# Second attention: keys and queries made partly in the expert loop, partly between its units, and values one unit later

**Profile.** The page is one execution under the profiler, slowest core; times in us unless marked ns, Lnnn a source line. Parts: engine busy times, 40 slices in busy tenths (PEclk is TensorE's granted clock), DMA queues, the critical chain, the costliest instruction groups (busy, mean ns, idle before and its releaser), DMA issues.

```text
span 1196.9 us, 16071 instructions
## 1 busy us (share of the span) xinstructions
PE 1127.7 (94%) x5356; PEld 838.7 (70%) x5356; DVE 861.6 (72%) x1546; ACT 684.9 (57%) x844; POOL 326.2 (27%) x233
## 2 busy tenths in 40 slices
PE   5999999999999999999999999999999989967767
PEld 3677777777777777777777777777777667644546
DVE  6776667777777777776667677777777766779878
ACT  3555565556555555555665656565556555455655
POOL 5333343211111111111112211112111234466531
PEclk9999999999999999999999999999999999979878
DMA  6000000000000000000000000000000000000001
GB/s 170 21 21 26 7 1 1 1 1 0 0 0 0 0 0 0 0 0 0 0 0 0 0 0 0 0 0 1 1 1 1 1 1 1 1 1 1 1 1 36
DMA packets 8974, 8.75 MB, mean 7 GB/s; under 512 B 3011, under 2 KB 7686, under 8 KB 8838
## 3 DMA queue, kind: packets, MB, share of 16 engines
q1 hardware_dynamic: 4758, 6.40, 1.7%
q10 hardware_dynamic: 4176, 1.84, 0.6%
HBM read 7.19 MB, written 1.05 MB: 7 GB/s over the span
## 4 chain that ended last, share of the span: by engine, by line
PE 81%; DVE 12%; ACT 2%; issue 2%; DMA 1%; POOL 1%; DVEq 0%; ACTq 0%; POOLq 0%
PE ps L1254 21%; PE ps L1256 21%; PE ps L1255 21%; PE ps L1282 10%; PE ps L1525 2%; DVE max_part L908 2%; DVE gmax L1154 1%; DVE p_lo L923 1%; DVE x_centred L869 1%; PE ps L1261 1%; DVE tile_stats L850 1%; DVE gsum L1161 1%; DMA ctxT<-in_ctxT_dram 1%; PE ps L1288 1%; PE ps L1689 1%
## 5 line engine op out<-in xcount | busy, mean ns | idle before, releaser
L603 ACT ACTIVATE p_hi<-ps 128x1024 fp32r<-128x1024 f32 x256 | 263.1, 1028 | 361.8 <-PE ps L1256 361.8
L908 DVE TENSOR_REDUCE max_part<-ps 128x1 f32<-128x512 f32 x512 | 337.4, 686 | 85.5 <-PE ps L1282 85.4
L487 POOL TENSOR_TENSOR p_lo<-p_full,p_hi 128x1024 fp32r<-128x1024 f32 x64 | 152.0, 2395 | 598.1 <-ACT p_full L609 598.1
L609 ACT ACTIVATE p_full<-ps 128x1024 f32<-128x1024 f32 x256 | 260.9, 1019 | 0.0
L923 DVE TENSOR_TENSOR p_lo<-p_full,p_hi 128x1024 fp32r<-128x1024 f32 x192 | 234.2, 1220 | 1.0
L1282 PE MATMUL ps<-ctxT_hi,q_hi 96*128 96x512 f32 x512 | 205.8, 412 | 3.4 <-DVE max_part L908 3.0
L1254 PE MATMUL ps<-q_hi,ctxT_hi 100*128 100x512 f32 x512 | 205.6, 401 | 0.9 <-DVE q_hi L918 0.9
L1254 PE MATMUL ps<-p_hi,ctx_hi 128*97 128x512 f32 x512 | 204.7, 400 | 1.5 <-POOL p_lo L487 0.9
L1256 PE MATMUL ps<-q_hi,ctxT_lo 100*128 100x512 f32 x512 | 202.1, 395 | 0.0
L1255 PE MATMUL ps<-q_lo,ctxT_hi 100*128 100x512 f32 x512 | 201.7, 394 | 0.0
L1256 PE MATMUL ps<-p_hi,ctx_lo 128*97 128x512 f32 x512 | 201.5, 394 | 0.0
(11 more groups left out here) (248 smaller groups left out, 1267.4 us busy)
## 6 DMA issues: line engine op xcount, KB each, us to landing
weight_stage<-in_w_dram SPq DMA_DIRECT2D x3, 576.0 KB, 3.4
x_tok<-in_x_dram ACTq DMA_DIRECT2D x4, 256.0 KB, 6.3
out_dram<-x_tok SPq DMA_DIRECT2D x4, 256.0 KB, 2.3
ctx_k<-in_ctx_dram ACTq DMA_DIRECT2D x1, 768.0 KB, 15.1
ctxT<-in_ctxT_dram SPq DMA_DIRECT2D x1, 768.0 KB, 9.4
wq0T<-in_wq_dram SPq DMA_DIRECT2D x1, 512.0 KB, 3.9
wo<-in_wo_dram SPq DMA_DIRECT2D x1, 512.0 KB, 11.3
wk0T<-in_wk_dram SPq DMA_DIRECT2D x1, 384.0 KB, 5.3
```

The costliest lines, as they stand in the source:

```text
L487: pool.tensor_tensor(p_lo[:, j % 4, :], p_f[:, j % 2, :], f32(p_hi[:, j % 4, :]), ALU.subtract).then_inc(pl_pool_done, 1)
L603: nc.scalar.activation(p_hi[:, j % 4, :], src, ACT.Exp, scale=SCORE0).then_inc(ph_done, 1)
L609: nc.scalar.activation(p_f[:, j % 2, :], src, ACT.Exp, scale=SCORE0).then_inc(pf_done, 1)
L908: nc.vector.reduce_max(mx_part[:, k // NC, k % NC:k % NC + 1], ps[:, max_bank(k, first), :], axis=AX).then_inc(mx_read, 1)
```

**Starting point.**

| | us |
|---|---|
| median of 3 runs | 1198.83 (1198.25 to 1201.56) |
| profiled execution, its own time | 1198.66 |
| its span in the profile | 1196.9 |
| PE, DVE, ACT, POOL busy in the span | 1127.7, 861.6, 684.9, 326.2 |
| last expert output product begins | 1043.61 |
| first scores of the second attention begin | 1056.23 |

**Computes.**

```python
x = x + xattn0(layernorm(x), ctx)          # 8 heads over all 2048 tokens
x = x + experts(layernorm(x))              # 16 experts and a shared one
x = x + xattn1(layernorm(x), ctx)          # below
x = x + ternary_ffn(layernorm(x))

def xattn1(x, y, ...):                     # B=32 batches, N=64, M=64, 16 heads of 8
    q = (x @ Wq + bq).reshape(B, N, 16, 8)
    k = (y @ Wk + bk).reshape(B, M, 16, 8)
    v = (y @ Wv + bv).reshape(B, M, 16, 8)
    attn = softmax(einsum('bnhd,bmhd->bhnm', q, k) / sqrt(8))
    out = einsum('bhnm,bmhd->bnhd', attn, v).reshape(B, N, 128)
    return relu(out @ W1 + b1) @ W2 + b2
```

**Change tried.** Keys and queries of the first chunk are made in the expert loop (K_AT, LN3_TURN, Q1_AT give the steps), and unit 0's scores are issued in its last steps. The rest of keys, turns, queries and of the last chunk's normalisation is spread over units 0 to 9. The keys are masked by ScalarE straight from PSUM, where before ScalarE copied them and VectorE or GpSimd masked them. The values of a unit come one unit after the turn of its probabilities, with four single buffers for the turned ones. kT1 and qT1 get places in SBUF that are free earlier. The diff, cut to its core:

```diff
+        pT1 = [xc[:, n * G1:(n + 1) * G1, :].rearrange("p g q -> p (g q)") for n in range(3)] + [neg_part[:]]
...
+        def turned_units(u):
+            return [u - U1_LAG] if U1_LAG <= u < NU + U1_LAG else []
         def values_units(u):
-            return [0, 1] if u == U1_LAG else [u - U1_LAG] if u > U1_LAG + 1 else []
+            return [u - U1_LAG - 1] if u > U1_LAG else []
...
+        K_AT = (24, 35)
+        LN3_TURN = (27, 36)
+        Q1_AT = (30,)
+        K_BANK = (7, 6, 4, 7)
...
-        LN3_AT = FT + 5
+        LN3_AT = (FT + 5, 2 * FT + 5, 3 * FT + 6)
...
...
+            def k1_out(n, part):
+                act.wait_ge(kT_done, n + 1)
+                for j in range(part * HP // 2, (part + 1) * HP // 2):
+                    nc.scalar.activation(batches(kT1, n)[:, :, j, :], by_batch(K_BANK[n]), ACT.Copy,
+                                         scale=mask_pair[:, j:j + 1]).then_inc(k_masked, 1)
...
+                if u - 1 in LN3_TURN:
+                    ln_high(3, LN3_TURN.index(u - 1))
+                if u - 1 in Q1_AT:
+                    q1_out(Q1_AT.index(u - 1))
+                if u in (K_AT[0] + 1, K_AT[0] + 2):
+                    k1_out(0, u - K_AT[0] - 1)
+                if u == U + 1:
+                    load_function(ACT.Exp)
+                    k1_out(1, 0)
...
+                for v in turned_units(u):
+                    turn_out(v)
+                if u == 7:
+                    ln_high(3, 3)
+                if u == 9:
+                    q1_out(3)
+                if u < NU:
                     exp1(u)
+                if u == 0:
+                    k1_out(1, 1)
+                    q1_out(1)
+                if u in (1, 2):
+                    k1_out(2, u - 1)
+                if u == 1:
+                    ln_high(3, 2)
+                if u == 3:
+                    q1_out(2)
+                if u in (4, 5):
+                    k1_out(3, u - 4)
...
-            add_back(0, NC - 1, 6 + (NC - 1) % 2)
-            ln_scale(3, NC - 1)
-            for n in range(NC):
-                ln_low(3, n)
-            for j in range(HP):
-                nc.vector.tensor_scalar(batches(kT1, 0)[:, :, j, :], act_f[:, 0].rearrange("p (b m) -> p b m", m=M),
-                                        mask_pair[:, j:j + 1], None, ALU.mult).then_inc(k0_masked, 1)
+                if u - 1 == LN3_TURN[0]:
+                    ln_low(3, 0)
...
             for u in range(NU + U1_LAG):
+                if u == 2:
+                    ln_low(3, 2)
+                if u == 3:
+                    ln_scale(3, 3)
+                if u == 7:
+                    ln_low(3, 3)
                 if u < NU:
                     soft1(u)
+                if u == 0:
+                    ln_low(3, 1)
+                if u == 1:
+                    add_back(0, NC - 1, 6 + (NC - 1) % 2)
                 if 1 <= u <= NU:
                     sums1(u - 1)
...
+                if u in K_AT:
+                    n = K_AT.index(u)
+                    pe.wait_ge(x_ready, n + 2)
+                    project_keys(n)
+                if u == LN3_TURN[0]:
+                    pe.wait_ge(k_masked, HP)
+                    ln_turn(3, 0)
+                if u == LN3_TURN[1]:
+                    pe.wait_ge(a_done, U - 2)
+                    ln_turn(3, 1)
+                if u == Q1_AT[0]:
+                    pe.wait_ge(Y_copied, 3)
+                    project1(0)
...
+                if u == U:
+                    scores1(0)
...
-            for u in range(NU + U1_LAG):
-                if u < NU:
+            for u in range(NU + U1_LAG + 1):
+                if 1 <= u < NU:
                     scores1(u)
-                if u == U1_LAG:
-                    for n in range(1, NC):
-                        project1(n)
-                    pe.wait_ge(q1_copied, NC)
-                for v in values_units(u):
+                if u == 0:
+                    pe.wait_ge(a_done, U - 1)
+                    project1(1)
+                    project_keys(2)
+                if u == 1:
+                    turn_back(Y_copied, NC - 1, 6 + (NC - 1) % 2)
+                    pe.wait_ge(k_masked, 2 * HP)
+                    ln_turn(3, 2)
+                if u == 3:
+                    project1(2)
+                    pe.wait_ge(x_ready, NC)
+                    project_keys(3)
+                    pe.wait_ge(k_masked, 3 * HP)
+                for v in turned_units(u):
                     pe.wait_ge(pn_done, v + 1)
-                    if v >= 4 and v % 2 == 0:
-                        pe.wait_ge(oT_done, v // 2 - 1)
                     for b in range(2):
                         probs_turn(2 * v + b)
-                    for b in range(2):
-                        values1(2 * v + b)
+                if u == 7:
+                    pe.wait_ge(oT_done, 1)
+                    ln_turn(3, 3)
+                if u == 9:
+                    pe.wait_ge(oT_done, 2)
+                    project1(3)
...
+                for v in values_units(u):
...
+                    for b in range(2):
+                        values1(2 * v + b)
```

More of the change, by code:

```diff
@@ L172, in two_layer_xattn_ffn @@
         act_g = sb("act_gate", [P, 2, W])
-        sb("attention_operands", [P, 2 * W])
-        sb("attention_operands_too", [P, 2 * W - 64])
+        sb("early_queries", [P, N])
         cT = sb("coef_T", [P, N], F32R)
@@ L178, in two_layer_xattn_ffn @@
         sb = sb_in(x1)
-        kT1 = sb("kT1", [P, B, HP, M])
-        qT1 = sb("qT1", [P, B, 2, M])
         UW = 4 * GU * 2 * M
         p1_own = sb("p1", [P, 2 * UW])
+        qT1 = sb("qT1", [P, B, 2, M])
+        kT1 = sb("kT1", [P, B, HP, M])
         p1 = [a.rearrange("p (e b g k) -> p e b g k", e=2, b=2, g=GU) for a in (
@@ L188, in two_layer_xattn_ffn @@
             stage[:, 0:UW], wt_raw[:].rearrange("p k f -> p (k f)")[:, 0:UW])]
-        pT1 = xc[:].rearrange("p (n g) q -> p n g q", g=G1)
+        pT1 = [xc[:, n * G1:(n + 1) * G1, :].rearrange("p g q -> p (g q)") for n in range(3)] + [neg_part[:]]
         gmax, gsum, ginv = (sb(n, [P, 2, 8 * GU]) for n in ("gmax", "gsum", "ginv"))
@@ L221, in two_layer_xattn_ffn @@
             "att", "q_projected q_hi q_lo A_current o_copied y recip_den")
-        kT_done, kT_copied, k0_masked, k_masked, v_done, v_copied = sems("kv1", "k k_copied k0_masked k_masked v v_copied")
+        kT_done, k_masked, v_done, v_copied = sems("kv1", "k k_masked v v_copied")
         lg_done, sh_done, ex_done, coef_done, cT_done, cT_copied, route_zero = sems(
@@ L268, in q1_bank @@
         def q1_bank(n):
-            return n if n == 0 else 4 + n
+            return (6, 5, 6, 7)[n]
         U = NC * FT
@@ L341, in ln_bank @@
                 return MX_BANK if n == 2 else Q_BANK
+            if k == 3:
+                return (7, 4, 6, 6)[n]
             return Q_BANK if k == 1 and n >= 2 else LN_BANK[k] + n
@@ L521, in _ @@
                     inverse_root(2, NC - 1)
-                if u >= LN3_AT + 2 and (u - LN3_AT - 2) % FT == 0:
-                    inverse_root(3, (u - LN3_AT - 2) // FT)
+                if u - 2 in LN3_AT:
+                    inverse_root(3, LN3_AT.index(u - 2))
                 if low_by_pool(u):
@@ L528, in _ @@
             inverse_root(3, NC - 1)
[L530 to L534, removed]
             def o1_low(n):
@@ L539, in o1_low @@
                 pool.tensor_tensor(chunk(xT_lo, n), chunk(oT, n), f32(chunk(xT_hi, n)), ALU.subtract).then_inc(ol_done, 1)
-            pool.wait_ge(masks_done, 1)
-            for j in range(HP):
-                mask_keys(1, j)
             for u in range(NU):
-                if u < 2 * HP:
-                    mask_keys(2 + u // HP, u % HP)
                 pool.wait_ge(ginv_done, u + 1)
                 pool.tensor_tensor(unit_rows(u), unit_rows(u), bc(ginv[:, u % 2], M), ALU.mult).then_inc(pn_done, 1)
-                if u >= 9 and u % 4 == 1:
-                    o1_low((u - 9) // 4)
+                if u >= 8 and u % 4 == 0:
+                    o1_low(u // 4 - 2)
             o1_low(NC - 2)
@@ L691, in _, with q1_out @@
             silu(1)
+            def k1_out(n, part):
+                act.wait_ge(kT_done, n + 1)
+                if n + part == 0:
+                    act.wait_ge(masks_done, 1)
+                for j in range(part * HP // 2, (part + 1) * HP // 2):
+                    nc.scalar.activation(batches(kT1, n)[:, :, j, :], by_batch(K_BANK[n]), ACT.Copy,
+                                         scale=mask_pair[:, j:j + 1]).then_inc(k_masked, 1)
+            def q1_out(n):
+                act.wait_ge(q1_done, n + 1)
+                for r in range(2):
+                    last = nc.scalar.activation(batches(qT1, n)[:, :, r, :], by_batch(q1_bank(n)), ACT.Identity,
+                                                scale=mask2[:, r:r + 1], bias=bq_odd[:, r:r + 1])
+                last.then_inc(q1_copied, 1)
             def moe_high(u):
@@ L752, in turn_out @@
```

(99 more changed lines are left out.)

**After the run.** The kernel needs nearly the same time, 0.41% less.

| | before | changed |
|---|---|---|
| median, us | 1198.65 (6 runs, 1198.25 to 1201.56) | 1193.95 (6 runs, 1193.10 to 1199.13) |
| ratio to before | | 0.9959, 95% interval 0.9944 to 0.9974 |
| profiled execution, its own time | 1198.66 | 1199.13 |
| span in the profile | 1196.9 | 1197.4 |

The change saves 4.7 us, 0.41%. So stages are counted here from one instruction that lies behind those falls and ahead of everything the change moves: ScalarE's copy of the second chunk's expert output, at 1004.42 us before and at 1010.12 after.

A forecast was written before the change was run, and what follows sets the result against it. VectorE was taken to set the pace from the expert loop to the second attention's last units, busy 51.22 of 59.00 us. About 18 us gained less 9 given back leaves 9: 1190 us, range 1184 to 1196.

The forecast's parts named there:

- the work and waits given back between the units: Between the second attention's units: VectorE gets 5 to 6 us of moved work and some 3 to 4 us of idle time.
- The first maximum starts 11 to 12 us earlier, though the loop grows.: Ahead of the second attention's first unit: VectorE's first maximum near 1047 instead of 1058.36, with the expert loop 2 to 4 us longer.
- The gap of 6.64 us of idle VectorE ahead of the fifth unit goes.: Among the second attention's units: VectorE's one idle gap of 6.64 us vanishes; with the earlier first maximum about 18 us.
- Values one unit behind earn 1 us at most.: In the second attention's units: the lag hides a copy, but units are already close to VectorE's pace; 1 us at most.
- The tail changes nothing.: In the kernel's tail: the forecast gave it no gain.
- It would be slower if the new waits in the loop stalled TensorE by over a microsecond a unit.: Last nine expert units: in-order waits behind ScalarE stall TensorE and the first units stall again, 1204 us; slower had chance 0.05.

The follow-up runs named there:

- run 2: Not a follow-up run: the words are part of "run 2 us of projections", what TensorE did after waiting 2.38 us and before the eight score products.

**Why the prediction was right, and where it missed.**

The forecast was 1190 us (1184 to 1196) and faster; measured were 1193.95, 4.7 us less than before instead of some 9. The 4 us between are one term, the work and waits given back between the units, which was sized too small. The main cause of the measured outcome: VectorE paces this part, and the first unit's maximum now comes 11.3 us earlier, because the serial work ahead of it is made in the expert loop or between the units. The part in the loop decides: with the first chunk's keys and queries alone put back behind the loop the first maximum came 4.6 us later, the kernel took 1202.73 us, 1.0017 of before, and the whole gain was gone. The gain can be kept only with the other part: with the values put back into the unit in which their probabilities are turned the kernel took 1208.26 us, 1.0072 of before.

- *The first maximum starts 11 to 12 us earlier, though the loop grows.* Right: 11.3 us, counted from ScalarE's copy of the second chunk's expert output, which lies ahead of everything that the change moves. By the same count the loop's last output product begins 3.3 us later (39.19 us before, at 1043.61; 42.49 after, at 1052.61), within the 2 to 4 us allowed for, and the scores are issued ahead of that product.
- *The gap of 6.64 us of idle VectorE ahead of the fifth unit goes.* Right, VectorE does not wait there any more. Its reason was half right. It named only the query projections that move away. With them moved and the values left in the unit of the turns, 4.20 us of idle time stood there again; with the values one unit later alone in the kernel before, the gap shrank to 3.83 us. That the 6.6 us came in full although the forecast gave the lag next to nothing was luck in part.
- *Values one unit behind earn 1 us at most.* This step failed. In the kernel before the lag alone is worth 3.0 us at the end (ratio 0.9978). Beside the moved products it is worth 13.0 us, 9.5 of them by the sixteenth maximum; what makes the other 3.5 stays open. The copies of queries and keys that ScalarE makes between the units lie in the two PSUM banks of the values, so values of the same unit wait for them, 5.47 and 3.80 us in the trace, with the next scores behind them on TensorE. The step looked at the copy of the probabilities only, and not at who holds the banks.
- *VectorE gives back 5 to 6 us of work and 3 to 4 us of idle time, 9 in all.* This term was too small: it was 13.3 us (11.34 at the first maximum plus the 6.64 of the gap, less the 4.69 that are left at the sixteenth maximum). The idle time ahead of the second unit was 4.21 us: the second unit's scores, which had all they needed, stood on TensorE behind a query projection that waited for a low part. That it counts in full is shown by putting the second unit's scores ahead of the query projection: the second maximum came 4.3 us earlier and the end 3.9. The addition with its statistics (2.1), the scaling (2.6 us, where 1.68 was put) and three low parts (some 0.6 each, as VectorE's instructions overlap a little) are 6.5 us. The rest, 2.6 us, was not foreseen: 1.38 us in which VectorE waits for a low part's high part just ahead of the eighth unit, and small waits for scores.
- *The tail changes nothing.* Nearly: from the sixteenth maximum to the end it takes 74.48 us before and 73.97 after.
- *It would be slower if the new waits in the loop stalled TensorE by over a microsecond a unit.* That did not happen: from 1010 us to the first scores TensorE waits for other engines only twice, 0.68 us at 1040.81 for GpSimd's low part, which comes behind ScalarE's copy of the queries, and 0.42 us at 1050.21 for VectorE's low part.

The Trainium skill, in "Perfetto Trace Analysis", section "Tensor Engine Instruction (MATMUL, LD_WEIGHTS)", calls ScalarE, VectorE and GpSimd strict FIFO. The trace agrees for VectorE: moved behind the eighth unit's maximum and subtraction, the low part that waited 1.38 us no longer held them up, and two steps took 8.53 us instead of 9.94.

**What to carry to other kernels.**

When work moves out of a serial stretch to between the units of a pipeline, look up which buffers it fills there: a product that shares a bank with another's output puts its copy's wait on that output, and a lag of one unit may be needed only to absorb this. Two parts of a change can be worth little or less than nothing alone and something together, so undo each part once. And in each engine's list, put first what can run first: here eight score products that were ready stood behind a projection that was not, and cost 4 of the 18 us that the change had won.

**What the runs showed that was not expected.**

The same eight score products took 1.13 us at a granted clock of 1.00 and 2.08 us at 0.50, and 0.50 was what they got after TensorE had waited 2.38 us, run 2 us of projections, and come to them. If that wait is what lowered the clock, it cost its length and nearly one microsecond more. With these scores put ahead of the projection the wait was 1.23 us, the granted clock stayed at 1.00, and the next sixteen score products took 2.00 us. The part of the kernel ahead of the change does not take the same time in every execution either. In the profiled executions before and after, VectorE's first product of the expert loop begins at 938.33 and at 942.56 us, 4.2 us apart in code that is the same, nearly as much as the whole change is worth. The fall of the granted clock to 0.91 between 20 and 40 us is the smaller part of that: 3.4 us were lost by 31 us already, where the same score products of the first attention still took 0.78 us each at 28 us, against 0.49 from 20.7 us on in the other execution, with the granted clock given as 1.00 for both from 20 to 30 us.
